# Epsilon of the layer norms as a preset third triple of the aggregate

### What is the reference?

```python
def _layernorm(x, axis=-1, eps=1e-05):
    m = jnp.mean(x, axis=axis, keepdims=True)
    v = jnp.var(x, axis=axis, keepdims=True)
    return (x - m) / jnp.sqrt(v + eps)

x = _layernorm(x + attention(x, adj))             # L0
x = _layernorm(x + graph_attention(x, adj))       # L1
x = _layernorm(x + gcn_and_lstms(x, adj))         # L2
# L3: h = LN(L_norm @ x @ Wc); x1 = relu(h*g1+be1) + x; x2 = LN(x1 + attn(x1))*g2+be2
#     y = LN(x2 + gelu(x2 @ W1 + b1) @ W2 + b2)*g3+be3
x = _layernorm(x + y)
```

### What was edited?

The statistics buffer grows from six to nine numbers per tile. The last three, a triple of count 0, mean 0 and summed squares 128 epsilon, are written once by GpSimd in its step of constants (two memsets for each of six buffers). The aggregate reads all nine numbers. The separate epsilon step, its buffer and its semaphore go out; GpSimd waits for the aggregate and reads the variance from it, at a stride of two numbers. The order of the steps that stay is kept.

```diff
 def tile_stats(nc, dve, tiles, st9, g, res_ready, st9_ready, count=GROUP):
     after(dve, res_ready, g + 1)
     for k in range(count):
-        x = nc.vector.bn_stats(st6[:, k, :], tiles[:, k, :])
+        x = nc.vector.bn_stats(st9[:, k, 0:6], tiles[:, k, :])
 def tile_moments(...):
     for k in range(count):
-        x = nc.vector.bn_aggr(mv[:, k, :], st6[:, k, :])
+        x = nc.vector.bn_aggr(mv[:, k, :], st9[:, k, :])
     x.then_inc(stats_ready, 1)
-def add_eps(nc, dve, var, mv, n, s):
-    dve.wait_ge(s["stats_ready"], n + 1)
-    nc.vector.tensor_scalar(var, mv[:, :, 1], EPS, None, ALU.add).then_inc(s["var_ready"], 1)
+def preset_eps(nc, buffers):
+    for st9 in buffers:
+        nc.gpsimd.memset(st9[:, :, :, 6:8], 0.0)
+        x = nc.gpsimd.memset(st9[:, :, :, 8:9], EPS * P)
+    return x
...
         nc.gpsimd.memset(t["bg9"][:, :, :], 0.0).then_inc(s["rows_zeroed"], 1)
+        preset_eps(nc, [t["norms"][0]] + [n[0] for n in t["tr"]["norms"] + t["mlp"]["norms"]]).then_inc(s["eps_ready"], 1)
...
     def moments(a):
+        if a == 0:
+            dve.wait_ge(load["eps_ready"], 1)
...
 # GpSimd, the same in the three stages
-        after_nop(pool, norm["var_ready"], i + 1)
-        nc.gpsimd.tensor_tensor(rs[:, b, :], var[:, b, :], t["half"][:, 0:PART], ALU.pow).then_inc(norm["rstd_ready"], 1)
+        after_nop(pool, norm["stats_ready"], i + 1)
+        nc.gpsimd.tensor_tensor(rs[:, b, :], mv[:, b, :, 1], t["half"][:, 0:PART], ALU.pow).then_inc(norm["rstd_ready"], 1)
```

More of the change, by code:

```diff
@@ L132 @@
 VECTOR = """
[L133 to L156, removed]
-    fresh_kept:19 kept_part:19 t_scale:0 hidden:19 t_shift:0 t_skip:0 fresh_kept:21 kept_part:21 hidden:21 t_norm0:1
@@ L158 @@
[L158 to L162, removed]
@@ L173 @@
-    m_stats4:7 m_moments4:7 m_eps4:7 m_shift4:6 m_shift4:7
+    idle:0 copy_fused:0 copy_fused:1 symmetric:0 norm_square:0 masks:0 biased:0 row_max:0 first_power:0 keep_square:0
+    add_rows:0 keep_square:1 add_diagonal:2 biased:1 invert_trace:2 row_max:1 invert:0 keep_square:2 copy_fused_1:0
+    biased:2 keep_square:3 row_max:2 residual:0 stats:0 keep_square:4 invert:1 moments:0 add_diagonal:5 residual:1
+    shifts:0 stats:1 normalise_v:0 moments:1 invert_trace:5 biased:3 invert:2 shifts:1 row_max:3 normalise_v:1
@@ new lines @@
+    keep_square:5 residual:2 stats:2 keep_square:6 moments:2 row_max:4 shifts:2 invert:3 normalise_v:2 keep_square:7
+    add_diagonal:8 residual:3 row_max:5 invert:4 invert_trace:8 stats:3 keep_square:8 moments:3 residual:4
+    normalise_v:3 keep_square:9 shifts:3 stats:4 keep_square:10 invert:5 moments:4 add_diagonal:11 row_max:6
+    invert_trace:11 residual:5 keep_square:11 stats:5 keep_square:12 moments:5 shifts:4 invert:6 keep_square:13
+    add_diagonal:14 normalise_v:4 invert_trace:14 row_max:7 shifts:5 keep_square:14 normalise_v:5 residual:6
@@ new lines @@
+    keep_square:15 stats:6 moments:6 invert:7 keep_square:16 relu_1:0 low_W:0 shifts:6 add_diagonal:17 normalise_v:6
+    copy_m2:0 invert_trace:17 residual:7 relu_1:1 stats:7 moments:7 keep_square:17 copy_m2:1 split_first:0
+    keep_square:18 shifts:7 split_low:0 normalise_v:7 keep_square:19 add_diagonal:20 low_W:1 invert_trace:20
+    split_first:2 split_low:2 keep_square:20 fresh_part:0 scale_Wq:0 relu_1:2 keep_square:21 hidden:0 fresh_part:2
+    relu_1:3 hidden:2 split_low:6 copy_m2:2 copy_m2:3 keep_square:22 add_diagonal:23 fresh_part:4 hidden:4
@@ new lines @@
+    invert_trace:23 keep_square:23 split_first:1 split_first:3 keep_square:24 low_W:2 split_low:1 split_low:3
+    fresh_kept:6 kept_part:6 fresh_part:1 keep_square:25 hidden:1 hidden:6 copy_first:8 rayleigh:0 split_low:10
+    fresh_part:3 fresh_part:8 hidden:8 laplacian:0 hidden:3 split_low:12 fresh_kept:10 kept_part:10 split_low:7
+    hidden:10 fresh_part:5 fresh_kept:12 kept_part:12 hidden:5 hidden:12 copy_first:14 low_W:3 fresh_kept:7
+    kept_part:7 hidden:7 copy_first:9 fresh_part:14 split_low:16 split_low:11 hidden:14 fresh_part:9 fresh_kept:16
@@ new lines @@
+    kept_part:16 split_low:13 split_low:18 split_low:20 hidden:9 hidden:16 fresh_kept:11 kept_part:11 fresh_kept:18
+    hidden:11 kept_part:18 hidden:18 fresh_kept:13 kept_part:13 hidden:13 copy_first:15 fresh_kept:20 kept_part:20
+    split_low:17 hidden:20 fresh_part:15 t_res0:0 hidden:15 t_stats0:0 t_moments0:0 split_low:19 fresh_kept:17
+    t_norm0:0 t_res0:1 kept_part:17 t_stats0:1 t_moments0:1 hidden:17 split_low:21 t_stats1:0 t_moments1:0
+    fresh_kept:19 kept_part:19 t_scale:0 hidden:19 t_shift:0 t_skip:0 fresh_kept:21 kept_part:21 hidden:21 t_norm0:1
@@ new lines @@
+    t_res0:2 t_stats0:2 t_max:0 t_max:1 t_max:2 t_max:3 t_moments0:2 t_stats1:1 t_moments1:1 t_scale:1 t_shift:1
+    t_skip:1 t_norm0:2 t_invert:0 t_res0:3 t_stats0:3 t_moments0:3 t_norm0:3 t_stats1:2 t_moments1:2 t_scale:2 t_max:4
+    t_shift:2 t_skip:2 t_max:5 t_weigh:0 t_max:6 t_max:7 t_res2:0 t_stats2:0 t_moments2:0 t_invert:1 t_stats1:3
+    t_moments1:3 t_shift2:0 t_scale:3 t_shift:3 t_skip:3 t_max:8 t_max:9 t_max:10 t_max:11 t_weigh:1 t_x2:0 t_res2:1
+    t_stats2:1 t_invert:2 t_moments2:1 t_shift2:1 t_max:12 t_max:13 t_weigh:2 t_max:14 t_x2:1 t_max:15 t_res2:2
@@ new lines @@
+    t_stats2:2 t_moments2:2 t_invert:3 t_shift2:2 t_weigh:3 t_x2:2 t_res2:3 t_stats2:3 t_moments2:3 m_res3:0 m_res3:1
+    m_stats3:0 m_stats3:1 t_shift2:3 m_moments3:0 m_moments3:1 m_res3:2 m_stats3:2 m_shift3:0 m_moments3:2 m_res3:3
+    t_x2:3 m_stats3:3 m_gain3:0 m_moments3:3 m_res4:0 m_shift3:1 m_shift3:2 m_stats4:0 m_res3:4 m_moments4:0
+    m_shift3:3 m_stats3:4 m_gain3:1 m_res3:5 m_gain3:2 m_res4:1 m_moments3:4 m_res4:2 m_stats4:1 m_stats4:2 m_stats3:5
+    m_moments4:1 m_moments3:5 m_res3:6 m_gain3:3 m_moments4:2 m_shift3:4 m_res3:7 m_shift4:0 m_stats3:6 m_stats3:7
@@ L174 @@
+    m_res4:3 m_shift3:5 m_shift4:1 m_moments3:6 m_moments3:7 m_stats4:3 m_shift4:2 m_gain3:4 m_gain3:5 m_moments4:3
+    m_res4:4 m_res4:5 m_shift3:6 m_stats4:4 m_stats4:5 m_moments4:4 m_shift3:7 m_gain3:6 m_moments4:5 m_res4:6
+    m_shift4:3 m_gain3:7 m_stats4:6 m_shift4:4 m_moments4:6 m_res4:7 m_shift4:5 m_stats4:7 m_moments4:7 m_shift4:6
+    m_shift4:7
 """
@@ L214, in allocate @@
         top=sb("top", [P, 2, GROUP]), total=sb("total", [P, 2, GROUP]), inv=sb("inv", [P, 2, GROUP]),
-        norms=tuple(sb(n, s) for n, s in (("st6", [P, 2, GROUP, 6]), ("mv", [P, 2, GROUP, 2]), ("var", [P, 2, GROUP]),
+        norms=tuple(sb(n, s) for n, s in (("st9", [P, 2, GROUP, 9]), ("mv", [P, 2, GROUP, 2]),
                                           ("rstd", [P, 2, GROUP]), ("shift", [P, 2, GROUP]))),
@@ L237, in allocate @@
         top=sb("tr_top", [P, HEADS, GROUP]), total=sb("tr_total", [P, HEADS, GROUP]), inv=sb("tr_inv", [P, HEADS, GROUP]),
-        norms=[(sb(f"tr_st6_{n}", [P, 1, GROUP, 6]), sb(f"tr_mv_{n}", [P, 1, GROUP, 2]), sb(f"tr_var_{n}", [P, GROUP]),
+        norms=[(sb(f"tr_st9_{n}", [P, 1, GROUP, 9]), sb(f"tr_mv_{n}", [P, 1, GROUP, 2]),
                 sb(f"tr_rstd_{n}", [P, GROUP]), sb(f"tr_shift_{n}", [P, GROUP])) for n in range(3)])
@@ L246, in allocate @@
         shift=[sb(f"mlp_shift_{n}", [P, RING, PART]) for n in range(2)], skip=sb("mlp_skip", whole),
-        norms=[(sb(f"mlp_st6_{n}", [P, RING, PART, 6]), sb(f"mlp_mv_{n}", [P, RING, PART, 2]),
-                sb(f"mlp_var_{n}", [P, RING, PART]), sb(f"mlp_rstd_{n}", [P, RING, PART])) for n in range(2)])
+        norms=[(sb(f"mlp_st9_{n}", [P, RING, PART, 9]), sb(f"mlp_mv_{n}", [P, RING, PART, 2]),
+                sb(f"mlp_rstd_{n}", [P, RING, PART])) for n in range(2)])
     t["lstm"], t["tr"], t["gcn"], t["mlp"] = lstm, tr, gcn, mlp
@@ L282, in semaphores, with tile_stats, tile_moments @@
                        "mix_done mix_ready inv_turned invT_copied o_done res2_ready x2_ready")
-    s["tr"]["norms"] = [named(f"tr_norm{n}", "st6_ready stats_ready var_ready rstd_ready normed" + (" shift_ready" if n == 2 else ""))
+    s["tr"]["norms"] = [named(f"tr_norm{n}", "st9_ready stats_ready rstd_ready normed" + (" shift_ready" if n == 2 else ""))
                         for n in range(3)]
     s["mlp"] = named("mlp", "turned turned_copied up_done gelu_ready down_done gained res3_ready skip_ready res4_ready normed_a")
-    s["mlp"]["norms"] = [named(f"mlp_norm{n}", "st6_ready stats_ready var_ready rstd_ready shift_ready" + ("" if n else " normed"))
+    s["mlp"]["norms"] = [named(f"mlp_norm{n}", "st9_ready stats_ready rstd_ready shift_ready" + ("" if n else " normed"))
                          for n in range(2)]
     return s
-def tile_stats(nc, dve, tiles, st6, g, res_ready, st6_ready, count=GROUP):
+def tile_stats(nc, dve, tiles, st9, g, res_ready, st9_ready, count=GROUP):
     after(dve, res_ready, g + 1)
     for k in range(count):
-        x = nc.vector.bn_stats(st6[:, k, :], tiles[:, k, :])
-    x.then_inc(st6_ready, 1)
-def tile_moments(nc, dve, st6, mv, g, st6_ready, mv_free, mv_free_count, stats_ready, count=GROUP):
```

(73 more changed lines are left out.)

26 lines of the change are left out of this document (5 added, 21 removed).

### What did one profiled run look like?

How to read it: one execution, slowest core, us unless ns; L and a number is a source line. 1 busy time by engine, 2 the same in 40 slices (tenths; PEclk the granted TensorE clock), 3 DMA queues, 4 the chain that set the end, 5 groups by cost and what they waited for, 6 DMA issues and landing times.

```text
span 243.4 us, 4800 instructions; the slowest of 8 cores (239.3 to 243.4 us)
## 1 busy us (share of the span) xinstructions
PE 213.9 (88%) x1467; PEld 166.8 (69%) x1467; DVE 175.3 (72%) x655; ACT 175.0 (72%) x476; POOL 49.4 (20%) x69
## 2 busy tenths in 40 slices
PE   5699999999999989999999988979999897999700
PEld 2477888989786668674788776564867675789600
DVE  0158989899877477665556889799768847269992
ACT  2046789783676388857857825657698999989795
POOL 0329211111100000000000043004304020726472
PEclk9689999999999999999999999999999999999965
DMA  5989100000000000000000000000000000000023
GB/s 89 264 256 318 41 2 3 0 1 3 1 3 0 1 0 1 0 3 0 0 0 3 0 1 3 0 1 3 1 3 0 4 0 0 3 0 4 1 65 109
DMA packets 6859, 7.22 MB, mean 30 GB/s; under 512 B 1201, under 2 KB 5809, under 8 KB 6578
## 3 DMA queue, kind: packets, MB, share of 16 engines
q1 hardware_dynamic: 6544, 6.76, 9.8%
q10 hardware_dynamic: 290, 0.15, 0.2%
HBM read 5.85 MB, written 1.05 MB: 28 GB/s over the span
## 4 chain that ended last, share of the span: by engine, by line
PE 58%; ACT 16%; DVE 14%; issue 6%; DMA 3%; POOL 2%; POOLq 0%; ACTq 0%; SPq 0%; DVEq 0%
PE bank L1071 8%; PE bank L1046 4%; ACT gate L1088 3%; ACT raw L1322 3%; PE bank L703 3%; PE bank L1024 3%; PE bank L667 3%; PE bank L1026 3%; PE bank L1025 3%; DMA x<-in_xT_dram 3%; PE bank L541 3%; ACT raw L1313 3%; DVE mlp_st L296 2%; PE bank L676 2%; PE bank L1201 2%
## 5 line engine op out<-in xcount | busy, mean ns | idle before, releaser
L1088 ACT ACTIVATE gate<-bank,cols 128x512 f32<-128x512 f32 (+2 forms) x78 | 40.7, 563 | 13.6 <-PE bank L1071 10.9
L1492 POOL TENSOR_TENSOR tr_rstd<-tr_var,half 128x4 f32<-128x4 f32 x12 | 12.3, 1029 | 132.2 <-DVE tr_var L311 132.1
L1071 PE MATMUL bank<-state,raw 128*128 128x256 f32 (+2 forms) x96 | 28.3, 439 | 0.3 <-DVE state L1144 0.2
L1024 PE MATMUL bank<-token_high,W_high 128*128 128x256 f32 (+2 forms) x60 | 22.3, 372 | 1.9 <-ACT gate L1088 1.8
L1322 ACT ACTIVATE raw<-bank,tr_top 128x128 f32<-128x128 f32 x64 | 22.7, 409 | 0.0
L1071 PEld LDWEIGHTS bank<-state,raw 128*128 128x128 f32 x96 | 17.6, 190 | 7.0 <-issue 2.9
L1025 PE MATMUL bank<-token_high,W_low 128*128 128x256 f32 (+2 forms) x60 | 19.7, 328 | 0.0
L1026 PE MATMUL bank<-token_low,W_high 128*128 128x256 f32 (+2 forms) x60 | 19.7, 328 | 0.0
L1322 ACT ACTIVATION_READ_ACCUMULATOR raw<-bank,tr_top 128x1 f32 x64 | 16.0, 250 | 0.0
L1102 ACT ACTIVATE gate<-cell 128x512 f32<-128x512 f32 (+2 forms) x22 | 11.1, 511 | 6.1 <-DVE cell L1134 4.5
L835 POOL TENSOR_TENSOR rstd<-var,half 128x4 f32<-128x4 f32 x8 | 8.1, 1015 | 31.1 <-DVE var L311 26.6
(11 more groups left out here) (220 smaller groups left out, 576.8 us busy)
## 6 DMA issues: line engine op xcount, KB each, us to landing
raw<-in_lstm_dram SPq DMA_DIRECT2D x2, 1024.0 KB, 13.8
x<-in_xT_dram SPq DMA_DIRECT2D x4, 256.0 KB, 6.5
X<-in_x_dram SPq DMA_DIRECT2D x4, 256.0 KB, 7.0
out_dram<-x SPq DMA_DIRECT2D x8, 128.0 KB, 1.8
Wlate<-in_late_dram SPq DMA_DIRECT2D x1, 704.0 KB, 12.8
rep<-in_affine_dram SPq DMA_DIRECT2D x1, 384.0 KB, 12.6
Wfuse<-in_fuse_dram SPq DMA_DIRECT2D x2, 128.0 KB, 4.3
bg<-bpart SPq DMA_DIRECT2D x9, 0.5 KB, 1.7
```

Of the source, the lines that this page charges most:

```text
L1024: nc.tensor.matmul(bank(t, k, b, g), t["W_high"][:, q, g, :], high, start=True, stop=False)
L1071: nc.tensor.matmul(bank(t, k, b, g), t["raw"][:, 1, q * GATES + g, :], view(L["state"], k, b), start=False, stop=True) \
L1088: nc.scalar.activation(view(L["gate"][g], k, b), bank(t, k, b, g), ACT.Tanh if g == G else ACT.Sigmoid, bias=t["cols"][:, q * GATES + g:q ...
L1492: nc.gpsimd.tensor_tensor(rs[:, :], var[:, :], t["half"][:, :], ALU.pow).then_inc(s["norms"][n]["rstd_ready"], 1)
```

### What were the times without the change?

| | before |
|---|---|
| median of 3 runs | 245.96 us (245.67 to 246.09) |
| span of the profiled execution, slowest core | 243.4 us (cores 239.3 to 243.4) |
| PE busy | 213.9 us, 88% |
| DVE (VectorE) busy | 175.3 us, 72%, 655 instructions |
| ACT (ScalarE) busy | 175.0 us, 72% |
| POOL (GpSimd) busy | 49.4 us, 20%, 69 instructions |
| chain that ended last | PE 58%, ACT 16%, DVE 14%, issue 6%, DMA 3%, POOL 2% |

### Did it help?

The edit saved 0.89% of the run time.

| | before | changed |
|---|---|---|
| median | 245.67 us (7 runs) | 243.60 us (7 runs, fastest 242.89) |
| ratio | | 0.9911, 95% interval 0.9889 to 0.9932 |
| span of the profiled execution, slowest core | 243.4 us | 241.2 us (cores 238.7 to 241.2); its own time 242.95 us |
| DVE busy, instructions | 175.3 us, 655 | 172.4 us, 619 |
| POOL busy, instructions | 49.4 us, 69 | 49.3 us, 81 |

The change made the kernel 2.1 us faster by the medians, 1.7 to 2.7 us by the interval. One run of 271.52 us, with one die at a granted clock of 0.80 to 0.87, is among the seven and is left out of the ratio.

What follows compares the result with a forecast made beforehand. Bounds: mostly TensorE to about 140 us, then partly norms, VectorE full from 218 to 232 us. Gains 0.8 + 0.7 + 0.28 + 0.25 = 2.0 us, about 1.7 after TensorE's take-back: 244.3 us, range 243.2 to 245.4.

Steps and rivals of the forecast that it cites:

- A norm on the chain gives 0.27 us by its hop: Transformer norm on the chain: aggregate's end to power falls from 0.41 to 0.14 us; crossed three times, 0.8 us.
- Two norms at 141 and 163 us, 0.54 us together: Two of three transformer norms the chain crosses (141, 163, 218 us): 0.27 us less at each by the shorter hop.
- Sixteen slots of 0.08 us in the last stage, 0.95 us of them counted: Last stage: nine removed epsilon slots before 232 us give 0.7 us; six later ones, half counted for gaps, 0.25.
- The attention layers bring nothing, TensorE being full: Up to about 140 us the chain runs mostly through busy TensorE, so shorter norms in two attention layers gain nothing.
- The time takes back part of it, so 1.7 us: Whole kernel: terms sum to 2.0 us; TensorE's order takes back part of the early 0.8, leaving about 1.7 us.
- Slower if an aggregate's slot grows with the numbers it reads, by 0.04 us: Aggregates: 1.3 us lost in the last stage, 0.5 on three norms, giving 246.5 us; slower by over 0.2%: chance 0.05.
- The memsets are hidden: Kernel start: twelve added GpSimd memsets should cost nothing, as GpSimd afterwards sits idle for 2 us.

### Why was the prediction right in its sum and wrong in its terms?

The kernel came out at 243.6 us, 0.89% under the kernel before (interval 0.68% to 1.11%); forecast were 244.3 us in a range of 243.2 to 245.4. The gains below are read from the traces, VectorE step by step: us gained on the kernel before by a given step, counted from a common one at 22 us. The main cause is twofold, and both halves were named: the hop from VectorE to GpSimd is shorter, and 36 instructions are gone from VectorE's list. With the 36 back in their places, unused, only the hop short, and VectorE's list moved by six waits that are already met, the trace gains 0.76 us; with the instructions gone and the hop made as long as before by four waits that are already met, it gains 0.79 us; the change gains 1.81 us.

Some 0.19 us in each of the three is luck of place: an aggregate at 237 us starts 0.30 us after the step ahead of it in the kernel before, where it is record 828 of VectorE's trace, and 0.11 to 0.12 us after it in these three, and also in a kernel that changes nothing but the attention norms. Without it the hops alone give 0.57 us, the free list alone 0.61, and the change 1.62. The two parts are of like size. That they add to 1.18 and not to 1.62 has three reasons that the traces show, of which none was taken away by itself: in the kernel with the unused instructions three powers take 0.23 to 0.26 us longer, the kernel with the long hop has a late GpSimd instruction of its own (0.34 us late at one attention norm, 0.32 us behind after it), and at the last attention norm only both together gain.

- *A norm on the chain gives 0.27 us by its hop.* Right in mechanism: from the aggregate's end to the power it took 0.41 to 0.42 us and takes 0.14 to 0.15. At 218 us the trace gained 0.24 us and at the last norm 0.28, against 0.27 and 0.28 forecast.
- *Two norms at 141 and 163 us, 0.54 us together.* Too large: the trace gained 0.37 us from 140 to 219 us, 0.21 at the first. At the second the chain moved over to ScalarE's exponentials beside it, 5.71 us in a row, so a shorter norm there stopped counting.
- *Sixteen slots of 0.08 us in the last stage, 0.95 us of them counted.* This term was mis-sized: the slot was right (0.07 us where one goes), the sum was not. From the shift at 218 us to the last aggregate the trace gained 0.53 us, and 0.19 of them are the aggregate at 237 us, so 0.34 by slots. The aggregates gave back an estimated 0.2 us over the stage's 32, since three more numbers are read: the second of a run starts 105 ns after the first instead of 92, and every later one 3 ns later; and at one step VectorE ran into ScalarE's normalisation and gave back 0.25 us.
- *The attention layers bring nothing, TensorE being full.* This is the step that failed. At the last attention norm the trace is 0.26 us ahead and at 140 us 0.39, and the later gains come on top of it. The earlier seven norms do give nothing lasting: 0.52 us ahead at 36 us falls back to 0.00 at the next step that waits for TensorE. The last one stands at the change of stage: the step behind its shift in VectorE's list makes the operand of TensorE's first LSTM products, and those start 0.25 us behind that step's end in both kernels (on core 3 at 63.68 us before and 63.26 after). What it gains is VectorE's own time and the hop together. Its epsilon stood directly behind its aggregate, so VectorE stood idle for its own result: 0.37 us passed from the start of the last aggregate to the start of the next step, and 0.07 pass now. From the end of that aggregate to the shift it took 1.72 us before and takes 1.52 in the change, but 1.71 with the short hop and the epsilon in place, and 1.69 with the epsilon gone and the hop long. With the change in the attention norms alone the time was the same as before (ratio 1.000), which looks like the forecast, but a late GpSimd instruction fell on that very norm (0.660 us from VectorE to the power, not 0.327), and the shift came 1.78 us after the aggregate. The lines are of core 3, before and after.

```profile
60.56 0.38 DVE L304 BATCH_NORM_AGGREGATE mv<-st 128x2 f32<-128x6 f32 x4
61.05 0.17 DVE L311 TENSOR_SCALAR var<-mv 128x4 f32<-128x4 f32 x1
61.16 0.41 DVE L570 TENSOR_SCALAR power<-bank,stat 128x128 f32<-128x128 f32 x1
```

```profile
60.32 0.40 DVE L301 BATCH_NORM_AGGREGATE mv<-st 128x2 f32<-128x9 f32 x4
60.64 0.37 DVE L570 TENSOR_SCALAR power<-bank,stat 128x128 f32<-128x128 f32 x1
```

- *The time takes back part of it, so 1.7 us.* The terms that were too large (0.17 and 0.42 us) and the one left out (0.39 us) nearly cancel; the trace's 1.81 us are near the 1.7 for that reason, and 0.19 of them are luck of place. The measured time fell by 2.1 us, with 1.7 to 2.7 us in its interval.
- *Slower if an aggregate's slot grows with the numbers it reads, by 0.04 us.* It grows by 3 ns, 13 ns at the second of a pair. The kernel before with the wide aggregates, the memsets and one wait more on VectorE loses 0.56 us in the trace (ratio 1.0023), but with the one wait and nothing else it loses 0.48 (ratio 1.0039); the width itself is left with about 0.1 us.
- *The memsets are hidden.* Right: behind them GpSimd still waits 1.44 us for VectorE.

The slot of 0.07 us, less than half of the 0.158 us that the records of the last stage show as mean duration of an epsilon instruction, agrees with the Trainium skill, "Perfetto Trace Analysis", section "Optimizing Scalar/DVE Operations": it puts a fixed cost of about 60 ns on a VectorE instruction on SBUF and says that the profiled latency is about twice the busy time, as the end of one overlaps the next.

What stays open: more of the change's 1.81 us than the 0.19 found may be luck of place. It takes 58 records out of VectorE's stream (848 to 790), so every later instruction moves, and one such delay is worth up to 0.35 us. No kernel here held the place fixed while making the change.

### What carries over to other kernels?

A small instruction between an engine and its successor costs twice: its own slot on a full engine (0.07 us of a recorded 0.16), and its latency on a chain (0.27 us with the semaphore's way). Price the two apart, and look at what stands ahead of it: directly behind the step whose result it reads, as 14 of the 36 epsilons here, it took VectorE 0.19 to 0.30 us in place of 0.07 wherever the step behind it had nothing to wait for. Count both also at the change of stage of a stretch that another engine fills. When a part of a change is tried alone, line the traces up step by step before believing the time: the kernel before with one already met wait more lost 0.48 us in the trace, nearly as much as either half of the change is worth. And look at where a gain arises: the kernel with only the attention norms changed gained 0.18 of its 0.23 us in a stage that it leaves as it was. To lengthen or pad a stream, use waits that are already met, and look at the trace to see that they arrived.

### What did the runs show of the hardware?

- A step without data to wait for can be some 0.35 us late by its place in the instruction stream. Counted in the records of an engine's trace, waits included, the place is the same in all kernels here. On GpSimd it is record 65: the sixth attention norm in the change, the eighth where the attention norms or the last stage alone were changed, the fourth with four waits more per norm (0.906 us where its neighbours have 0.570). On VectorE record 444 is the step at 144 us in the four kernels where that step is late. In the kernel before, record 444 is a wait behind it, and that wait comes 0.39 us after the start of the 0.69 us step ahead of it, where in the four kernels it comes 0.04 us after: late as well, but hidden under the step. VectorE records 60, 188 and 828, which lie 128 or a multiple of it from there, are 0.11 to 0.35 us late too where a short step stands ahead of them (0.425 against 0.085 us at number 60, 0.26 to 0.28 against 0.09 to 0.10 at 188, 0.30 against 0.11 to 0.12 at 828); record 572, in the same row, was on time in a kernel with a short step ahead of it (0.069 us), so not every such place delays. The profiles list instruction loads on two queues, here those of the page after:

```profile
q8 instruction: 12, 0.20, 0.3%
q14 instruction: 12, 0.10, 0.1%
```

  The packets of the second, 8,192 bytes each, include one that starts 0.65 to 0.8 us behind the late VectorE step; it starts at the same time in the kernel before, which has no late step there, and with six instructions more on VectorE it starts 4.7 us earlier. That the refill of code is what delays the step fits this, but no run shows it. The Trainium skill, "Runtime: NRT & Kernel Launch", section "Instruction fetch mechanics", says that an engine's code is refilled in blocks of 16 KiB and that crossing a boundary is mostly hidden. The first queue here has packets of 16,384 bytes, the second of 8,192; whether the delays of up to 0.35 us are such crossings stays open.
- Every wait with an empty instruction that stands behind the one that is met last costs GpSimd 61 ns, even when it is met already: 0.144 us from VectorE's end to the power with none behind it, 0.327 with three, 0.388 with four. In the attention norms the wait for the aggregate stands first and the three others behind it.
- Aligned on one VectorE step, the cores of one run agree within 0.06 us over the next 60 us, and two runs of the same program within 0.02 to 0.08 us at the end, while the undisturbed times of one kernel scatter by more than 1 us (242.89 to 244.62 us for the change). Differences of 0.1 us can be read from such traces and not from the times.
